# Rotating queries and keys: one projection, a DMA swap of the pairs and GpSimdE, instead of two projections and VectorE

## The edit

For 14 of the 16 query and key blocks (all but the first block of layer 0) the rows are projected once, into the E ring. ScalarE copies them to SBUF, four DMAs of 32 partitions each lay the pairs' other rows beside them, and GpSimdE multiplies by cosine and sine, adds and splits. The weights' columns are permuted so that the two rows of a pair lie 32 partitions apart. The split of maxima comes first among the GpSimdE jobs of its position. The long GpSimdE jobs of rotation are placed at positions without a mask, and many side jobs of the first 40 positions stand at other positions. The key rows of the second block are issued by SyncE instead of ScalarE.

```diff
-BY_ACT = {("ks", 0, 0), ("ks", 0, 1)}
+BY_ACT = {("ks", 0, 0)}
 FIXED = {
     -1: [("stats", 0, 0, 0), ("angle", 0, 0, 0), ("norm", 0, 0, 0), ("angle", 0, 0, 1, 2), ("xt", 0, 0, 0), ("stats", 0, 1, 0),
          ("angle", 0, 1), ("sin", 0, 0), ("cos", 0, 0), ("sin", 0, 1), ("masks",), ("angle", 0, 2, 0),
          ("q", 0, 0), ("k", 0, 0),
          ("qs", 0, 0), ("qload", 0, 0, 0, 1, 2), ("ks", 0, 0), ("kload", 0, 0, 0, 1, 2), ("v", 0, 0),
-         ("norm", 0, 1, 0), ("xt", 0, 1, 0), ("cos", 0, 1), ("table",), ("stats", 0, 2, 0), ("stats", 0, 3, 0),
-         ("angle", 0, 2, 1, 2), ("turn", 0), ("sign",)],
-    0: [("q", 0, 1), ("qs", 0, 1)],
-    1: [("k", 0, 1), ("ks", 0, 1), ("kload", 0, 1, 0, 1, 2)],
-    2: [("v", 0, 1)],
-    3: [("sin", 0, 2)],
-    4: [("bin", 0)],
-    6: [("turn", 1)],
-    7: [("cos", 0, 2), ("norm", 0, 2, 0)],
-    8: [("bin", 1)],
-    10: [("xt", 0, 2, 0)],
-    11: [("turn", 2)],
-    13: [("deq",)],
-    14: [("q", 0, 2), ("qs", 0, 2)],
-    16: [("k", 0, 2), ("ks", 0, 2)],
-    17: [("v", 0, 2)],
-    18: [("turn", 3)],
-    19: [("angle", 0, 3, 0)],
-    20: [("angle", 0, 3, 1)],
-    21: [("angle", 0, 3, 2)],
-    22: [("turn", 4)],
-    23: [("sin", 0, 3)],
-    24: [("norm", 0, 3, 0)],
-    25: [("cos", 0, 3), ("turn", 5)],
-    26: [("angle", 1, 0, 0)],
-    27: [("angle", 1, 0, 1)],
-    28: [("angle", 1, 0, 2), ("xt", 0, 3, 0)],
-    31: [("sin", 1, 0)],
-    38: [("cos", 1, 0)],
-    30: [("q", 0, 3), ("qs", 0, 3)],
-    32: [("k", 0, 3), ("ks", 0, 3)],
-    33: [("v", 0, 3)],
+         ("norm", 0, 1, 0), ("xt", 0, 1, 0), ("cos", 0, 1), ("angle", 0, 2, 1, 2)],
+    5: [("v", 0, 1)],
+    9: [("table",)],
+    11: [("stats", 0, 2, 0)],
+    12: [("angle", 1, 0, 0)],
+    13: [("angle", 1, 0, 1)],
+    16: [("angle", 1, 0, 2), ("sign",)],
+    17: [("norm", 0, 2, 0)],
+    20: [("bin", 0)],
+    21: [("xt", 0, 2, 0)],
+    25: [("angle", 0, 3, 0)],
+    26: [("turn", 1), ("angle", 0, 3, 1)],
+    27: [("sin", 0, 2), ("sin", 1, 0), ("angle", 0, 3, 2)],
+    28: [("sin", 0, 3), ("v", 0, 2), ("cos", 0, 2)],
+    30: [("bin", 1), ("stats", 0, 3, 0)],
+    33: [("turn", 0)],
+    35: [("turn", 2)],
+    36: [("cos", 1, 0)],
+    61: [("deq",)],
+    62: [("cos", 0, 3)],
+    104: [("spread", 3)],
+    113: [("turn", 3)],
+    114: [("turn", 4)],
+    116: [("turn", 5)],
 }
+
+PROJECTIONS = {("q", 0, 1): (0, 4, 5), ("k", 0, 1): (3, 8, 10), ("q", 0, 2): (25, 29, 31), ("k", 0, 2): (27, 32, 37)}
+
+GAP, K_GAP = 3, 5
+
+PREP_3, PREP_1 = 56, 92
...
-EARLY = {"out", "q", "k", "proj", "down", "at", "xt", "v", "maxt", "turn", "spread", "up", "gelu"}
-WHOLE_JOBS = {"xt", "q", "k", "v", "at", "proj", "up", "down", "turn", "spread", "out"}
-
-E_JOBS = {"xt": 1, "v": 1, "at": 1, "maxt": 1, "turn": 1, "spread": 2, "up": 1}
+EARLY = {"out", "qp", "kp", "proj", "down", "at", "xt", "v", "maxt", "turn", "spread", "up", "gelu"}
+WHOLE_JOBS = {"xt", "qp", "kp", "v", "at", "proj", "up", "down", "turn", "spread", "out"}
+
+E_JOBS = {"xt": 1, "v": 1, "at": 1, "maxt": 1, "turn": 1, "spread": 2, "up": 1, "qp": 1, "kp": 1}
...
+    def turn_rows(kind, l, b, p, r=None, s=None):
+
+        if r is None:
+            r = next(at for at in range(p + GAP, p + 99) if at not in long)
+            s = next(at for at in range(r + 1, p + 99) if at not in long)
+            long.update((r, s))
+        side[p].append((kind + "x", l, b))
+        side[r].append((kind + "r", l, b))
+        side[s].append((kind + "s", l, b))
+        return s
...
-                side[p].append(("msplit", n))
+                side[p].insert(0, ("msplit", n))
...
-                q = put(q + 1, ("q", l, b), ("qs", l, b))
-                move_rows(q, "qload", l, b)
-                q = put(q + 2, ("k", l, b), ("ks", l, b))
-                if b != 2 or (0, 3) in e_end:
-                    move_rows(q, "kload", l, b)
+                q = put(q + 1, ("qp", l, b))
+                move_rows(turn_rows("q", l, b, q), "qload", l, b)
+                q = put(q + K_GAP, ("kp", l, b))
+                s = turn_rows("k", l, b, q)
+                if (l, b) != (1, 2) or (0, 3) in e_end:
+                    move_rows(s, "kload", l, b)
                 else:
...
-SIDE, M_AT, E_AT, PV_AT, POSITIONS = plan()
+FIRST_E_AT = plan(set())[2]
+SIDE, M_AT, E_AT, PV_AT, POSITIONS = plan({p for p, (n, t) in FIRST_E_AT.items() if t >= TPB * UNITS[n][1]})
...
-            eng.wait_ge(m_read, M_USE[kind[0], l, b] + 1)
-            link(eng.tensor_tensor(t[:, 0, :], t[:, 0, :], t[:, 1, :], ALU.add))
+            if (l, b) == (0, 0):
+                eng.wait_ge(m_read, M_USE[kind[0], l, b] + 1)
+                link(eng.tensor_tensor(t[:, 0, :], t[:, 0, :], t[:, 1, :], ALU.add))
...
+        def rotate(eng, link, job):
+
+            kind, l, b = job[0][0], job[1], job[2]
+            t = T12[kind + "s"]
+            eng.wait_ge(swapped[kind], 16 * 4 * (SWAP_NO[kind][kind + "x", l, b] + 1))
+            if l == 0:
+                eng.wait_ge(cos_ready[l, b], 1)
+            else:
+                eng.wait_ge(e_read, E_USE["spread", b] + 2)
+            eng.tensor_tensor(t[:, 0, :], t[:, 0, :], CS[:, b, 0, :], ALU.mult)
+            link(eng.tensor_tensor(t[:, 1, :], t[:, 1, :], CS[:, b, 1, :], ALU.mult))
+            link(eng.tensor_tensor(t[:, 0, :], t[:, 0, :], t[:, 1, :], ALU.add))
...
+                    if job[0] in ("qx", "kx"):
+
+                        kind, l, b = job[0][0], job[1], job[2]
+                        sp.wait_ge(e_read, E_USE[kind + "p", l, b] + 1)
+                        t = T12[kind + "s"]
+                        for at in range(0, P, 32):
+                            sp.dma_start(t[at:at + 32, 1, :], t[at ^ 32:(at ^ 32) + 32, 0, :]).then_inc(swapped[kind], 16)
...
+            def project_rows(job):
+                kind, l, b = job[0][0], job[1], job[2]
+                bank = e_bank(E_USE[job])
+                pe.wait_ge(e_read, E_USE["xt", l, b, 0] + 1)
+                if l == 1:
+                    pe.wait_ge(e_read, E_USE["turn", 0] + 1)
+                pe.matmul(PS[:, bank, :], WQK[:, l, (0, 2)[kind == "k"], :], XNT[:, :], start=True, stop=True)\
+                  .then_inc(e_full, 1)
...
-            def round_terms(job):
-                kind, l, b = job
-                no, i = TERM_NO[kind][job], HALFWAY[job]
-                t, s = T12[kind], SPL[kind]
-                if no >= 1:
-                    before = previous(TERM_NO[kind], job)
-                    act.wait_ge((q_loaded if kind == "qs" else k_loaded)[before[1:]], 16 * 2 * PARTS)
-                for n in range(2):
-                    act.wait_ge(halfway, 2 * i + n + 1)
-                    act.activation(s[:, n, :], t[:, n, :], ACT.Copy).then_inc(terms[kind], 1)
+            def keep_rows(job):
+                kind, l, b = job[0][0], job[1], job[2]
+                split = kind + "s"
+                bank = full(job)
+                no = TERM_NO[split][split, l, b]
+                act.wait_ge(terms[split], 3 * no)
+                if kind == "q":
+                    before = sum(1 for j in GELU_NO if JOBS.index(("gelu",) + j) < JOBS.index(job))
+                    if before:
+                        act.wait_ge(gelu_done, before)
+                act.activation(T12[split][:, 0, :], PS[:, bank, :], ACT.Copy).then_inc(e_read, 1)
...
+                    if job[0] in ("qr", "kr"):
+                        rotate(pool, link, job)
```

More of the change, by code:

```diff
@@ L124, with plan @@
 DOWN_GAP = (4, 2)
-def plan():
+def plan(diagonal):
     side = defaultdict(list)
+    long = set(diagonal)
     def move_rows(p, kind, l, b):
@@ L132, in move_rows @@
             side[at].append((kind, l, b, term))
+    def turn_rows(kind, l, b, p, r=None, s=None):
[7 more added lines that the diff above has]
+        return s
     for p, jobs in FIXED.items():
         side[p] += jobs
-        for job in jobs:
-            if job[0] in ("q", "k") and p >= 0 and (job[0] + "s",) + job[1:] not in BY_ACT:
-                move_rows(p, job[0] + "load", *job[1:])
+    for (kind, l, b), at in PROJECTIONS.items():
+        side[at[0]].append((kind + "p", l, b))
+        move_rows(turn_rows(kind, l, b, *at), kind + "load", l, b)
     m_at, e_at, pv_at = {}, {}, {}
@@ L141, in plan @@
     m_end, e_end = {}, {}
-    heavy = {p for p, jobs in FIXED.items() if any(job[0] in ("q", "k", "v", "xt", "turn") for job in jobs)}
+    heavy = {p for p, jobs in FIXED.items() if any(job[0] in ("v", "xt", "turn") for job in jobs)}
+    heavy |= {at[0] for at in PROJECTIONS.values()}
     def put(p, *jobs):
@@ L154, in plan @@
     late_k = False
-    waiting = []
-    spreads = [0, 1, 2, 3]
+    waiting = [(PREP_3, "prep", 0, 3)]
+    spreads = [0, 1, 2]
     free = 0
@@ L200, in plan @@
                 continue
-            if what == "prep" and b == 3 and (0, 3) not in e_end:
+            if what == "prep" and ((l, b) == (1, 3) and (0, 3) not in e_end or b == 1 and p < PREP_1):
+                continue
```

(52 more changed lines are left out.)

## The program it belongs to

```python
x = x + _L0_attn_ref(_layernorm(x), w_qkv, w_o, log_scale)      # x: (1, 2048, 128)
x = x + _L0_ffn_ref(_layernorm(x), w1, b1, w2, b2)              # binarised weights, 512 wide, GELU
x = x + _L1_attn_ref(_layernorm(x), W_q, W_k, W_v, W_o)
x = x + _L1_ffn_ref(_layernorm(x), w_gate, w_up, w_down)        # dequantised weights, 384 wide, SiLU gate

# each attention: 16 heads of 8, causal over all 2048 rows
q, k = rotate(q, cos, sin), rotate(k, cos, sin)     # theta = position * frequency (layer 0: * scale of the head)
    x1, x2 = x[..., 0::2], x[..., 1::2]
    rx1, rx2 = x1 * cos - x2 * sin, x1 * sin + x2 * cos
scores = einsum('bhqd,bhkd->bhqk', q, k) / sqrt(8)  # -inf above the diagonal
out = einsum('bhqk,bhkd->bhqd', softmax(scores), v)
return out.reshape(b, n, d) @ w_o
```

## The kernel as it stood

| | |
|---|---|
| time, median of 3 runs | 1033.15 us (1024.9 to 1037.51) |
| the profiled execution | 1031.72 us, span 1030.0 us |
| mean granted clock of TensorE | 0.937 |
| busy: TensorE | 919.7 us (89%) |
| busy: VectorE | 782.2 us (76%) |
| busy: ScalarE | 682.1 us (66%) |
| busy: GpSimdE | 330.0 us (32%) |
| chain that ended last | TensorE 60%, VectorE 18%, GpSimdE 11%, issue 5%, ScalarE 4% |

### One profiled run, no edit

The page is one execution under the profiler, slowest core; times in us unless marked ns, Lnnn a source line. Parts: engine busy times, 40 slices in busy tenths (PEclk is TensorE's granted clock), DMA queues, the critical chain, the costliest instruction groups (busy, mean ns, idle before and its releaser), DMA issues.

```text
span 1030.0 us, 20433 instructions
## 1 busy us (share of the span) xinstructions
PE 919.7 (89%) x8093; PEld 328.6 (32%) x8093; DVE 782.2 (76%) x965; ACT 682.1 (66%) x1341; POOL 330.0 (32%) x558
## 2 busy tenths in 40 slices
PE   3379899998989998999999898989999999999985
PEld 1123332433233322332233323323333232333342
DVE  7865866689767898769987777897888879875123
ACT  2135667664756875758878675676887768888751
POOL 7655876351624112442010262510101110010320
PEclk9668989998989998989999999999999999999897
DMA  4221110010002000000000100200000000000000
GB/s 115 63 61 28 36 50 14 1 51 14 2 1 63 2 2 1 1 10 24 2 2 2 33 1 2 63 1 11 3 2 2 1 11 2 2 3 2 2 11 11
DMA packets 22024, 18.17 MB, mean 18 GB/s; under 512 B 2665, under 2 KB 21801, under 8 KB 21929
## 3 DMA queue, kind: packets, MB, share of 16 engines
q1 hardware_dynamic: 19384, 15.21, 5.3%
q10 hardware_dynamic: 2544, 1.65, 0.6%
HBM read 2.76 MB, written 1.05 MB: 4 GB/s over the span
## 4 chain that ended last, share of the span: by engine, by line
PE 60%; DVE 18%; POOL 11%; issue 5%; ACT 4%; ACTq 1%; DMA 0%; POOLq 0%; DVEq 0%
PE ps L710 21%; PE ps L681 13%; DVE max_parts L947 12%; PE ps L659 9%; PE ps L663 4%; PE ps L802 3%; ACT probs L1112 3%; PE ps L742 2%; POOL x_norm L489 2%; PE ps L787 1%; PE ps L792 1%; POOL probs L1303 1%; PE ps L777 1%; POOL ln_tmp L475 1%; PE ps L729 1%
## 5 line engine op out<-in xcount | busy, mean ns | idle before, releaser
L1112 ACT ACTIVATE probs<-ps 128x512 f32<-128x512 f32 (+2 forms) x1152 | 588.8, 574 | 197.1 <-PE ps L681 187.0
L947 DVE TENSOR_REDUCE max_parts<-ps 128x2 f32<-128x1024 f32 (+1 forms) x512 | 586.2, 1185 | 91.8 <-PE ps L659 58.8
L710 PE MATMUL ps<-probs,v_cols 128*32 128x256 f32 (+2 forms) x4136 | 342.2, 410 | 1.6 <-POOL probs L1303 1.5
L659 PE MATMUL ps<-k_rows,q_rows 48*128 48x512 bf16 (+3 forms) x832 | 162.6, 365 | 16.1 <-DVE max_parts L947 10.7
L681 PE MATMUL ps<-q_rows,k_rows 50*128 50x512 bf16 (+3 forms) x832 | 161.6, 359 | 7.7 <-ACT probs L1112 4.8
L1303 POOL TENSOR_SCALAR_AFFINE_SELECT probs<-probs 128x512 f32<-128x512 f32 x128 | 81.3, 637 | 234.3 <-ACT probs L1112 234.1
L710 PEld LDWEIGHTS ps<-probs,v_cols 128*32 128x32 f32 x4136 | 88.0, 109 | 149.6 <-issue 88.7
L681 PEld LDWEIGHTS ps<-q_rows,k_rows 50*128 50x128 bf16 x832 | 43.5, 94 | 184.6 <-ACT probs L1112 137.0
L681 PE MATMUL ps<-q_rows,k_rows_early 50*128 50x512 bf16 (+1 forms) x448 | 96.9, 370 | 4.0 <-ACT probs L1112 2.3
L940 DVE TENSOR_REDUCE max_parts<-ps 128x4 f32<-128x1024 f32 (+1 forms) x64 | 61.2, 957 | 45.5 <-PE ps L663 45.3
L659 PE MATMUL ps<-k_rows_early,q_rows 48*128 48x512 bf16 (+3 forms) x448 | 92.2, 361 | 1.9 <-DVE max_parts L947 1.3
(11 more groups left out here) (191 smaller groups left out, 744.8 us busy)
## 6 DMA issues: line engine op xcount, KB each, us to landing
q_rows<-qs_terms SPq DMA_DIRECT2D x96, 64.0 KB
k_rows<-ks_terms SPq DMA_DIRECT2D x48, 64.0 KB
k_rows<-ks_terms ACTq DMA_DIRECT2D x24, 64.0 KB
k_rows_early<-ks_terms SPq DMA_DIRECT2D x24, 64.0 KB
x_res<-in_L_attn_x SPq DMA_DIRECT2D x4, 256.0 KB, 6.7
q_rows<-neg_max_rows SPq DMA_DIRECT2D x64, 4.0 KB
out_x<-x_res SPq DMA_DIRECT2D x4, 256.0 KB, 2.3
w_t<-in_L_ffn_w SPq DMA_DIRECT2D x2, 256.0 KB, 3.9
```

The source lines that it names most:

```text
L659: last = pe.matmul(PS[:, bank + e, at:at + w], Q[rows, b, 2 * g + pair, P * q:P * (q + 1)], k[rows, 2 * g + pair, 0:w], start=True, stop=( ...
L710: last = pe.matmul(PS[32 * j:32 * (j + 1), O_BANK, q0 + lo:q0 + hi], VX[:, l, kt, v:v + 32], PR[:, s, at + lo:at + hi], start=(kt == 0 and ...
L947: dve.tensor_reduce(MX[:, c, q, 2 * pair:2 * pair + 2], PS[:, 2 * (use % 2):2 * (use % 2) + 2, 0:w], AX.X, ALU.max).then_inc(m_read, 1)
L1112: act.activation(PR[:, slot + i, 0:w_all], PS[:, E_BANK0 + use % E_BANKS, 0:w_all], ACT.Exp, scale=SCALE)\
```

## A guess before measuring

TensorE was taken to set the pace in the steady part. Gains of 17 + 5 + 3.5 = 25 us, less 4 us for new waits, took 1033.15 us to about 1011 us, range 991 to 1029.

## On the chip

New time over old: 0.9657, so faster.

| kernel | median us | runs us | ratio to before, 95% interval |
|---|---|---|---|
| before | 1035.33 | 1024.9 to 1038.13 | 1 |
| changed | 998.12 | 997.08 to 1000.03 | 0.9657 [0.9611, 0.9703] |

The change saves 3.4%, some 36 us (35.5 us by the ratio, 37.2 us by these two medians). The profiled execution of the changed kernel took 998.41 us, with a span of 996.4 us and a mean granted clock of 0.943.

The account below looks back on a forecast made before the run.

Parts of the forecast that it names:

- the dropped matmuls: In 14 of 16 query and key jobs, one of two projection matmuls goes: about 17 us less TensorE work.
- work moved behind the first maxima: Table, weight and statistics work between 40.3 and 45.5 us of the chain moves later: 5 us less.
- DMA issues taken from ScalarE: ScalarE no longer issues early key rows, 7 us on the chain; half counted, 3.5 us, as other queues were close behind.
- new waits: Swapping DMAs, and ScalarE copies waiting in order behind exponentials, give back an estimated 4 us over 14 jobs.
- The step that failed: In the steady part, GpSimdE has room for its added products and no long job ahead of a mask; no separate gain.
- The other side named in the prediction: GpSimdE late for three blocks' rows, engines stalling some 12 us at each, ending near 1045 us; slower by over 2%: 0.05.

## Afterwards

### Why the prediction was right in direction and range, and short in size

The prediction was 1011 us, from 991 to 1029, with TensorE as the engine that sets the pace: 17 us for the dropped matmuls, 5 us for work moved behind the first maxima and 3.5 us for DMA issues taken from ScalarE, less 4 us for new waits. The kernel took 998.12 us against 1035.33 us, ratio 0.9657 [0.9611, 0.9703]. TensorE does set the pace: from 500 to 600 us it is now busy 98.00 of 100 us.

**The main cause is where the side work stands, more than how queries and keys are rotated.** With the old rotation and all the new places the kernel took 1010.25 us against 1034.17 us: placement alone gives 23.9 us (17 to 29 us by its 95% interval), the new rotation 12.1 us on top of it. The prediction had 13 us for the rotation (17 less 4) and 8.5 us for places; so the rotation came out about as counted, by luck, since its parts did not (below), and what was missing lies in the places. The other way round, with the new rotation, the single projection and the feed-forward at its new places, but the early side jobs and the early blocks' projections at their old places, the kernel took 1026.03 us, ratio 0.9950 [0.9909, 0.9990].

In the traces GpSimdE does its jobs in the order in which they stand, and it masks the diagonal tiles that TensorE waits for. With the early jobs at their old places the chain of waits lay on GpSimdE from 51.21 to 79.24 us, on binarisation, normalisation and the second block's rotation, with a mask behind them. From the close of the first unit's row maxima to that of the fourth's it took 41.4 instead of 27.3 us, and TensorE stood still for 10.4 instead of 2.0 us. Later the third block's rotation and split, with angles, kept GpSimdE busy without pause from 98.83 to 128.5 us, no mask started between 110.53 and 119.25 us, and over the whole run TensorE waited 15.6 us for masks, against 4.2 us in the changed kernel. So 16.4 us of the delay were there before the third block's rotation, the one moved back onto masks, began; how the rest is divided between that rotation and the other early jobs was not taken apart. The Trainium skill, "Perfetto Trace Analysis" (section Tensor Engine Instruction), calls ScalarE, VectorE and GpSimdE strict FIFOs; the trace agrees, with 8.7 us from one mask to the next behind angles and rotation.

**The step that failed: the sum had no term for GpSimdE's queue.** The prediction noted that no long GpSimdE job now stands ahead of a mask in the steady part and gave that no price; it saw room on GpSimdE, busy 16.55 of 100 us there. Its total load was low, but it mattered which job stood ahead of which. In the crowded window from 75 to 127 us GpSimdE was busy 40.77 us with the early jobs at their old places and 41.14 us in the changed kernel, while TensorE stood still for 13.7 us in the one and 9.0 us in the other. With layer 0's feed-forward let back onto positions with masks the kernel took 1006.78 us, 8.7 us more. Around the last of these feed-forwards the chain lay on GpSimdE alone for 15 us, first cubes, then mask and cube in turn. The same work around it took 102.4 instead of 92.3 us: TensorE stood still for 4.9 us more, and its mean granted clock was 0.90 instead of 0.98. The clock left the higher of its two levels in and behind pauses of TensorE, though not at each: it was 0.82 from 560 to 570 us, with 3.3 us of idle time, 1.00 from 580 to 590 us, with 1.4 us, and 0.68 from 590 to 600 us, with 1.8 us. These 8.7 us and the 27.9 us above can't be added: each was measured with all the other changes in place, and the five changes taken back one by one cost some 57 us together, more than the whole gain.

**Right mechanism, wrong size: the dropped matmuls.** The prediction took 17 us: 14 times the mean of 1.21 us (38.8 us over 32). With the 14 matmuls computed again the kernel took 1007.87 us, 9.75 us more (5.5 to 14.5 us by its single runs), and they were busy 10.9 us, 0.78 us each. The mean misled, since it held projections made while the clock was low. In the chain of the kernel before, a pair of them (four records) took 3.79 us where the granted clock was 0.50, the lower level, and 1.98 us where it was 1.00:

```profile
48.92 3.79 PE ps L742 x4
...
89.08 1.98 PE ps L742 x4
```

A single one in the changed kernel takes 1.07 us in its chain, at a clock of 1.00, so the second of a pair costs 0.9 us there.

**The prologue, taken as 5 us.** With the table, statistics, weight turn and signs back ahead of the first maxima the kernel took 1002.60 us. The fourth unit was 5.0 us late, as the sum had it, but the last unit only 1.4 us. The step took a delay on the early chain for a delay of the end; how much of it reaches the end, 1.4 us by the trace or 4.5 us by the medians, stays open.

**ScalarE's DMA issues, taken as half of 7 us.** With the twelve issues on ScalarE the kernel took 1004.79 us, 6.7 us more. The prediction counted half, because other queues were close behind; no such half shows at the end. Exponentials stood behind the issues, one starting at 74.60 instead of 69.40 us. The Trainium skill, "DMA: Bandwidth & Descriptors" (section Issuing engines are not separate DMA queues), says that spreading DMAs over engines saves only the sequencer's time to initiate them, usually small beside the DMA. The trace gives that time as 7.8 us for twelve, 0.65 us each, where the swapping DMAs of the same 64 KB land a median 2.0 us after their issue; how long these twelve took no row gives. On an engine that feeds the path it was not small.

**The 4 us given back, and the way to a slower kernel.** No net loss from swaps and copies shows: the new rotation gained 12.1 us beside matmuls worth 9.75 us, a difference within the spread of the runs. The other side named in the prediction was GpSimdE late with a block's rows, ending near 1045 us. With the early jobs at their old places GpSimdE was late with the second block's, and when the first unit of the third block closed its row maxima that run was 13 us behind even the kernel before (249.7 against 236.6 us); yet it ended at 1026.03 us, under the kernel before.

### What to carry to other kernels

An engine with a low share of the whole (GpSimdE 37% here) can still set the pace if its short jobs for the path queue behind its long ones: look at its timeline where the path needs it, not at its share. Price a dropped instruction at the clock of the stretch where it ran, and at what it adds beside its neighbour. When moving work onto a slack engine, move the placement with it, and try the placement alone: here it held two thirds of the gain.

### What the runs showed that was not expected

Pauses of TensorE went with a loss greater than themselves. Around the last feed-forward of layer 0, with the feed-forward on positions with masks, TensorE stood still 4.9 us longer (9.2 against 4.3 us), yet the stretch grew by 10.1 us; the windows show the rest as a busy time of 93.20 instead of 88.00 us for the same groups of instructions (772 and 784 records), at a mean clock of 0.90 instead of 0.98. And delays of the opening differ in what they leave: 5.0 us of prologue shrank to 1.4 us by the end of the trace, 7.4 us of DMA issues shrank to 4.3 us on the way and stood at 7.8 us at the end.
